# A feed-forward, attention, feed-forward layer on one core: weight loads on another queue, later residual reloads, transposes moved into the first pair, and score rows cut three and two

**Profiler page.** One profiled execution on the slowest core, in us unless ns is written; L12 is line 12 of the kernel. 1 busy time (PEld: TensorE's weight loads), 2 busy tenths in 40 slices (PEclk: granted clock), 3 DMA queues, 4 the chain that ended last, 5 costly groups with the idle time before them and its releaser, 6 DMA issues. The chain is left out here.

```text
span 2113.0 us, 47384 instructions
## 1 busy us (share of the span) xinstructions
PE 2031.4 (96%) x14400; PEld 1896.4 (90%) x14400; DVE 1640.6 (78%) x3849; ACT 1316.0 (62%) x3222; POOL 1094.7 (52%) x1072
## 2 busy tenths in 40 slices
PE   6879999999999999999999999999999999999768
PEld 6878999999999999999999999999999999998668
DVE  7767788788777778887887777777878887777675
ACT  5656666666666666666666666666666666666453
POOL 4465555555455455555554555455555555554143
PEclk9989999999999999999999999999999999999979
DMA  5562111111212111111321111112231111111053
GB/s 183 197 214 76 51 50 45 43 44 42 84 52 72 45 50 50 50 45 47 84 69 53 50 39 40 50 50 69 69 85 42 45 37 50 46 34 50 21 192 109
DMA packets 106393, 143.81 MB, mean 68 GB/s; under 512 B 10608, under 2 KB 71536, under 8 KB 105456
## 3 DMA queue, kind: packets, MB, share of 16 engines
q1 hardware_dynamic: 104624, 137.01, 22.9%
q10 hardware_dynamic: 1728, 6.29, 0.9%
HBM read 71.96 MB, written 20.97 MB: 44 GB/s over the span
## 5 line engine op out<-in xcount | busy, mean ns | idle before, releaser
L1116 ACT ACTIVATE probs<-ps_s,neg_max 128x512 f32<-128x512 f32 (+3 forms) x768 | 442.7, 585 | 242.6 <-DVE neg_max L1235 242.5
L1123 ACT ACTIVATE pt_hi<-ps_s 128x512 fp32r<-128x512 f32 (+3 forms) x768 | 349.3, 493 | 356.1 <-PE ps_s L1400 355.8
L1047 POOL TENSOR_TENSOR qk_lo<-qk_raw,qk_hi 128x512 fp32r<-128x512 f32 x256 | 327.6, 1291 | 457.1 <-ACT qk_hi L1100 456.9
L1242 DVE TENSOR_TENSOR pt_lo<-ps_s,pt_hi 128x512 fp32r<-128x512 f32 (+3 forms) x768 | 402.8, 552 | 205.6 <-ACT pt_hi L1123 199.9
L1400 PE MATMUL ps_s<-idn,probs 128*128 128x128 f32 x2304 | 338.7, 274 | 2.5 <-ACT probs L1116 2.4
L1392 PE MATMUL ps_s<-qk_hi 128*128 128x512 f32 (+3 forms) x768 | 283.8, 370 | 4.9 <-DVEq L1314 2.5
L1400 PEld LDWEIGHTS ps_s<-idn,probs 128*128 128x128 f32 x2304 | 266.2, 140 | 16.9 <-ACT probs L1116 4.1
L1411 PE MATMUL ps_c<-pt_hi,v_hi 128*128 128x512 f32 (+3 forms) x768 | 268.8, 350 | 11.7 <-DVE pt_lo L1242 11.7
L1392 PE MATMUL ps_s<-qk_lo,qk_hi 128*128 128x512 f32 (+3 forms) x768 | 267.6, 348 | 0.0
L1411 PE MATMUL ps_c<-pt_hi,v_lo 128*128 128x512 f32 (+3 forms) x768 | 266.0, 346 | 0.0
L1411 PE MATMUL ps_c<-pt_lo,v_hi 128*128 128x512 f32 (+3 forms) x768 | 265.8, 346 | 0.0
(11 more groups left out here) (134 smaller groups left out, 5700.4 us busy)
## 6 DMA issues: line engine op xcount, KB each, us to landing
qk_raw<-rot SPq DMA_DIRECT2D x256, 128.0 KB, 2.3
qk_raw<-qk_raw SPq DMA_DIRECT2D x128, 128.0 KB, 2.2
raw_q<-in_L_attn_Wq_dram SPq DMA_DIRECT2D x34, 256.0 KB, 2.6
raw_k<-in_L_attn_Wk_dram SPq DMA_DIRECT2D x34, 256.0 KB, 2.5
raw_v<-in_L_attn_Wv_dram SPq DMA_DIRECT2D x33, 256.0 KB, 2.8
raw_o<-in_L_attn_Wo_dram SPq DMA_DIRECT2D x32, 256.0 KB, 2.8
x<-x SPq DMA_DIRECT2D x16, 512.0 KB, 4.0
ffn_gu_raw<-_L_ffn_gate_up_proj_dram SPq DMA_DIRECT2D x8, 512.0 KB, 7.4
```

Of the source, the lines that this page charges most:

```text
L1047: pool.tensor_tensor(qk_lo[:, kind, h, toks], qk_raw[:, kind, h, toks], f(qk_hi[:, kind, h, toks]), ALU.subtract).then_inc(qk_lo_done, 1)
L1116: act.activation(probs[:, s % 2, CH * c:CH * c + k], ps_s[score_bank(ci)][:, 0:k], ACT.Exp, bias=neg_max[:, s % 4:s % 4 + 1], scale=-1.0 i ...
L1123: act.activation(pt_hi[i // 4][:, 4 * c:4 * c + k // P, P * (i % 4):P * (i % 4) + P], ps_s[score_bank(ci)][:, 0:k].rearrange("p (j q) -> p ...
L1242: dve.tensor_tensor(pt_lo[i // 4][:, at[0], at[1]], ps_s[score_bank(ci)][:, 0:k].rearrange("p (j q) -> p j q", q=P), f(pt_hi[i // 4][:, at ...
```

**Old kernel.**

| | before |
|---|---|
| median of three runs | 2113.3 us (2111.43 to 2115.1) |
| profiled execution: its time, its span | 2114.92 us, 2113.0 us |
| TensorE busy (matmul) | 2031.4 us, 96% |
| VectorE busy | 1640.6 us, 78% |
| ScalarE busy | 1316.0 us, 62% |
| GpSimd busy | 1094.7 us, 52% |
| mean granted clock of TensorE | 0.987 |

**Reference program.**

```python
x = x + 0.5 * ffn(layernorm(x), gate_up, down)   # token t goes to expert t % 4; silu(gate) * up, then down; inner width 256
x = x + attention(layernorm(x), Wq, Wk, Wv, Wo)  # 16 heads of 128, rotary embedding on q and k, causal softmax
x = x + 0.5 * ffn(layernorm(x), gate_up, down)   # the same weights again
```

**Modification.** Four things are done.

1. The first attention loads are split. The four weights are issued by ScalarE in step (k, e) = (1, 3); the rope table, the first transposed batch and the mask stay with SyncE at (2, 0), which no longer waits there for the last normalisation. The scaling of the query weights and the first splits of weights move one step later.
2. SyncE reloads the residual of step n - 1 behind the store of step n, where it did so for step n behind the store of step n; the stores signal on two semaphores by the parity of e.
3. The transposes of the last two batches' results move. The second half of batch 2's goes from step (3, 2) to step (3, 3), and batch 3's four go into steps 0 and 1 of the first pair, into other banks; their stores are made in halves.
4. A row of five key blocks (i = 4) is cut into 3 and 2 blocks, where it was 4 and 1. The score matmuls, maxima, exponentials, transposes and splits follow `first_block`.

```diff
+LAST_TURN = (4, 7)
+FIRST_LOADS = (1, 3)
-QUERY_SCALED = (2, 1)
-WEIGHT_HI = {(2, 1): 0, (2, 2): 1, (2, 3): 2}
-WEIGHT_LO = {(2, 2): 0, (2, 3): 1, (3, 0): 2}
+QUERY_SCALED = (2, 2)
+WEIGHT_HI = {(2, 2): 0, (2, 3): 1, (3, 0): 2}
+WEIGHT_LO = {(2, 3): 0, (3, 0): 1, (3, 1): 2}
...
+    def turn_bank(k, j):
+        return ps_t[j % 2] if k < B else banks[LAST_TURN[j % 2]]
...
+        def store_turned(b, kt, count):
+            sp.wait_ge(xo_lo_done, count)
+            sp.sem_inc(sp_own, 1)
+            sp.dma_start(xnt[b, 0][:, kt], f(xo_hi[:, kt])).then_inc(xnt_half[kt], 16)
+            sp.dma_start(xnt[b, 1][:, kt], f(xo_lo[:, kt])).then_inc(xnt_half[kt], 16)
...
-                    sp.wait_ge(xn_done, 2 * B)
                     sp.wait_ge(dn_lo_done, E)
                     sp.wait_ge(xnt_stored, 32 + XNT_STORED_CREDIT)
                     sp.sem_inc(sp_own, 1)
                     ahead["loads"]()
...
-                sp.dma_start(by_token(dst, k)[:, :, e], x_out[:, :, e]).then_inc(stored, 16)
-                if not is_last(k):
-                    sp.wait_ge(stored, 16 * n + 16)
-                    if post:
-                        sp.wait_ge(xn_out_done, n + 1)
-                    sp.sem_inc(sp_own, 1)
-                    load_residual(k + 1, e)
...
+                store(n, k, e)
+                if n and not (is_last(k) and e):
+                    next_residual(n - 1, (n - 1) // E, (n - 1) % E)
...
+                if att and (k, e) == FIRST_LOADS:
+                    act.wait_ge(xn_done, 2 * B)
+                    act.sem_inc(act_own, 1)
+                    ahead["loads"]()
                 if att and is_last(k) and e == E - 1:
+                    turn_out_hi(k, (2, 3))
+                    normalise_out(n - 3, 0)
                     for kind in range(2):
                         ahead["qk_high"](0, 0, kind, 0, None)
+                    normalise_out(n - 2, 1)
...
-            act.wait_ge(xnt_stored, 32 * (B - 1) + XNT_STORED_CREDIT)
-            turn_out_hi(B, range(2))
-            att["rest"]["act_turn"] = lambda: turn_out_hi(B, range(2, 4))
+            def turn_last(kt):
+                act.wait_ge(xnt_half[kt], 32)
+                turn_out_hi(B, (2 * kt, 2 * kt + 1))
+            att["rest"]["act_turn"] = turn_last
...
-            turn_out(B, range(2), (xo_lo_done, 4 * B - 5))
-            att["rest"]["pe_turn"] = lambda: turn_out(B, range(2, 4), None)
+            att["rest"]["pe_turn"] = lambda kt: turn_out(B, (2 * kt, 2 * kt + 1), (xo_lo_done, 4 * B - 4))
...
+def first_block(s, c):
+    return 3 if s % NT == 4 and c == 1 else 4 * c
...
-    return [(first + c, c, min(CH, P * (i + 1) - CH * c)) for c in range(i // 4 + 1)]
+    return [(first + c, c, min(P * (i + 1), P * first_block(s, c + 1)) - P * first_block(s, c)) for c in range(i // 4 + 1)]
...
-            load_raw("q", 0)
-            load_raw("k", 0)
-            load_xt(0, 0)
             sp.dma_start(cs[:, :, :, :], rope).then_inc(rope_in, 16)
-            load_raw("v", 0)
-            load_xt(0, 1)
+            for half in range(2):
+                load_xt(0, half)
             sp.dma_start(msk[:, :], mask).then_inc(const_in, 16)
-            load_raw("o", 0)
...
+        def loads():
+            for w in "qkvo":
+                load_raw(act, w, 0)
...
-                if kind_of_body == "first" and s == 0:
-                    rest["pe_turn"]()
+                if kind_of_body == "first" and s < KT:
+                    rest["pe_turn"](s)
```

More of the change, by code:

```diff
@@ L179, in ffn_programs @@
     xn_out_done = signal("xn_out_done")
-    stored = signal("stored")
+    stored = [signal(f"stored{parity}") for parity in range(2)]
     xnt_stored = signal("xnt_stored")
+    xnt_half = [signal(f"xnt_half{kt}") for kt in range(KT)]
     sp_own = signal("sp_own")
@@ L228, in _, with store, next_residual @@
             load_residual(0, e)
+        def store(n, k, e):
+            sp.wait_ge(y_added, n + 1)
+            sp.sem_inc(sp_own, 1)
+            sp.dma_start(by_token(dst, k)[:, :, e], x_out[:, :, e]).then_inc(stored[e % 2], 16)
+        def next_residual(n, k, e):
+            sp.wait_ge(stored[e % 2], 16 * (n // 2) + 16)
+            if post:
+                sp.wait_ge(xn_out_done, n + 1)
+            sp.sem_inc(sp_own, 1)
+            load_residual(k + 1, e)
+        def store_turned(b, kt, count):
+            sp.wait_ge(xo_lo_done, count)
+            sp.sem_inc(sp_own, 1)
+            sp.dma_start(xnt[b, 0][:, kt], f(xo_hi[:, kt])).then_inc(xnt_half[kt], 16)
+            sp.dma_start(xnt[b, 1][:, kt], f(xo_lo[:, kt])).then_inc(xnt_half[kt], 16)
         for k in range(B):
@@ L239, in _ @@
                     ahead["loads"]()
-                if post and e == out_step(k) + 1 and not is_first(k):
+                if post and e == out_step(k) + 1 and not is_first(k) and not is_last(k):
                     sp.wait_ge(xo_lo_done, 4 * k)
@@ L245, in _ @@
                     sp.dma_start(xnt[k - 1, 1], f(xo_lo[:, :, :])).then_inc(xnt_stored, 16)
-                sp.wait_ge(y_added, n + 1)
-                sp.sem_inc(sp_own, 1)
-                sp.dma_start(by_token(dst, k)[:, :, e], x_out[:, :, e]).then_inc(stored, 16)
-                if not is_last(k):
-                    sp.wait_ge(stored, 16 * n + 16)
-                    if post:
-                        sp.wait_ge(xn_out_done, n + 1)
-                    sp.sem_inc(sp_own, 1)
-                    load_residual(k + 1, e)
-                if att and is_last(k):
-                    if e == 1:
+                if att and is_last(k) and e == E - 1:
+                    store_turned(k - 1, 0, 4 * k - 2)
+                    ahead["shift"](0, e)
+                    store_turned(k - 1, 1, 4 * k)
+                store(n, k, e)
+                if n and not (is_last(k) and e):
+                    next_residual(n - 1, (n - 1) // E, (n - 1) % E)
+                if att and is_last(k) and e < E - 1:
+                    if e == 2:
                         ahead["second_weights"]()
                     ahead["shift"](0, e)
-        sp.wait_ge(stored, 16 * B * E)
+        for parity in range(2):
+            sp.wait_ge(stored[parity], 8 * B * E)
         for c in range(NCH):
@@ L265, in _ @@
         if post:
[L267 to L271, removed]
+            for kt in range(KT):
+                store_turned(B - 1, kt, 4 * B - 2 + 2 * kt)
     @block.gpsimd
@@ L308, in body @@
             for e in range(E):
-                if post and not (is_first(k) and e == 0):
+                late = att and is_last(k) and e == E - 1
+                if post and not (is_first(k) and e == 0) and not late:
                     root_out(E * k + e - 1, (e - 1) % E)
@@ L319, in body @@
                         ahead["rotate"](0, idx)
+                if late:
+                    root_out(E * k + e - 1, (e - 1) % E)
         for c in range(NCH):
@@ L378, in turn_out_hi @@
                 act.wait_ge(xo_turned, 4 * k - 3 + j)
-                act.activation(xo_part(xo_hi, j), ps_t[j % 2][:, :], ACT.Copy).then_inc(xo_hi_done, 1)
+                act.activation(xo_part(xo_hi, j), turn_bank(k, j)[:, :], ACT.Copy).then_inc(xo_hi_done, 1)
         def sigmoid(n, e):
@@ L414, in body @@
                 if post and e == out_step(k):
-                    if not is_first(k):
+                    if not is_first(k) and not is_last(k):
                         turn_out_hi(k, (2, 3))
-                    for before in range(e):
-                        normalise_out(E * k + before, before)
+                    if not is_last(k):
+                        normalise_out(E * k, 0)
                 if e == 2 and k + 2 < B:
@@ L422, in body @@
                         fetch_input(k + 3, 0, 2 * k + 5)
-                if post and not 0 < e <= out_step(k) and not (is_first(k) and e == 0):
+                if post and not 0 < e <= out_step(k) and not (is_first(k) and e == 0) and not (is_last(k) and e == 3):
                     normalise_out(n - 1, (e - 1) % E)
@@ L450, in _ @@
         if att:
-            for idx in range(2):
-                ahead["v_copy"](0, idx)
             for n in range(3, 5):
                 ahead["weight_first"](n)
+            ahead["v_copy"](0, 0)
+            normalise_out(E * B - 2, E - 2)
+            ahead["v_copy"](0, 1)
             normalise_out(E * B - 1, E - 1)
@@ L528, in turn_out_lo @@
                 dve.wait_ge(xo_hi_done, 4 * k - 3 + j)
-                dve.tensor_tensor(xo_part(xo_lo, j), ps_t[j % 2][:, :].rearrange("p (e q) -> p e q", q=P),
+                dve.tensor_tensor(xo_part(xo_lo, j), turn_bank(k, j)[:, :].rearrange("p (e q) -> p e q", q=P),
                                   f(xo_part(xo_hi, j)), ALU.subtract).then_inc(xo_lo_done, 1)
@@ L570, in body @@
                 if att and is_last(k):
-                    for idx in (2 * e, 2 * e + 1):
-                        ahead["products"](0, idx)
+                    ahead["products"](0, 2 * e)
+                    if e == E - 1:
```

(86 more changed lines are left out.)

**Effect.** Run time went down by 0.9%.

The changed kernel takes 2093.59 us (median of four runs, 2093.03 to 2097.01) against 2114.16 us before: a ratio of 0.991, 95% interval 0.9898 to 0.9921, or 20.6 us less. The profiled execution happens to be the longest of the four: 2097.01 us, with a span of 2095.2 us against 2113.0.

The account below looks back on a forecast made before the run. The prediction took TensorE to bound the attention pairs. From 2113.3 us it took 9 (rows), 5 (query weights' wait) and 2 (last transposes) to reach 2097 us, with 2089 to 2108 eight times in ten.

Parts of the forecast that it names:

- The rows: Attention pairs, rows of five key blocks: 384 and 256 columns save 51 ns a pass, 9.8 us, 9 counted.
- The passage into the attention: First feed-forward stage, 80 to 100 us: earlier weight loads on ScalarE's queue and later scaling remove VectorE's wait, 5 us.
- the wait is what holds the stage: First feed-forward stage: VectorE's 6.6 us for late query weights leads to TensorE's longest wait of 6.1 us.
- The last transposes: Last transposes, spread over two steps: the remaining 1.7 us of TensorE's wait, 2 us with the waits around them.
- The slower side: First pair: transposes wait for store halves, hold up scores; shorter passes become VectorE waits; 2120 us; chance of slower 0.03.

**Why the prediction was right, and where it was off.**

The prediction gave 2097 us with a range of 2089 to 2108; 2093.59 us was measured, 20.6 us less than before where 16 were forecast.

**Main cause.** Two of the four parts account for the whole gain. With the three-and-two rows and the later residual reloads alone the kernel took 2092.2 us, a ratio of 0.9895 (0.9879 to 0.9912); the whole change has 0.991 (0.9898 to 0.9921). The rows alone took 9.5 us off, the reloads alone 13.7 us. The rows win where TensorE is the limit, in the pairs. The reloads win before the first pair: each had stood in SyncE's program behind the landing of the store just issued (7.6, 3.5 and 9.2 us in three steps), and the first attention loads and shifts behind it.

**The rows: right in mechanism and size.** The prediction said that a score pass of 128 columns costs nearly what one of 256 costs, so that 384 and 256 columns are cheaper than 512 and 128 by 51 ns a pass, 9.8 us over 3 passes and 64 rows, of which it counted 9. The rows alone took the kernel from 2114.49 to 2104.95 us, 9.5 us less; each of the thirty middle pairs became 0.30 us shorter. In the trace matmuls of 128 columns follow each other at 0.11 us and those of 256 at 0.12 us, and the weight loads of the narrow ones also start 0.11 us apart; that the load is what sets that step fits, but was not tried by itself. Cutting rows of six blocks three and three as well gained nothing inside the interval (2094.4 us), as it should if only the narrow pass is dear and evenness has no worth.

**The passage into the attention: right in sign, mis-sized, and the term that carries it was missing.** The prediction saw VectorE wait 6.6 us for the first query weights and credited the move of the loads to ScalarE's queue and the later scaling with 5 us. That the wait is what holds the stage failed as a step. The later scaling alone took that wait away and left the kernel at 2112.19 us, a ratio of 0.9993 (0.9983 to 1.0003): what was won at 90 us was lost by 130 us, in 4.0 us of waits for residuals and 5.2 us behind the shifts of the first queries and keys. All of these are issued by SyncE, and SyncE stood in each step until the store it had just issued had landed, so that it could reload the buffer: 7.6 and 3.5 us before the weights' loads, 9.2 us behind them. The later reloads, which let the loads and shifts go out 8.7 and 15 us earlier, were part of the change, and the prediction gave them no term. Alone they brought the first exponential from 147.1 to 134.8 us and the time from 2114.49 to 2100.75 us. In the sum the passage had 5 + 2 = 7 us; the whole gain of 20.6 less the 9.5 of the rows leaves 11. In part it was luck that the sum came within 3.4 us: beside the reloads, the two parts to which it credited 7 us add nothing that the runs show.

**The last transposes: 2 us credited, none found.** In the changed kernel the first pair takes 58.9 us with all of them inside it; in the kernel that has only the rows and the reloads it takes 55.9 us, and its first exponential comes 0.9 us later. The times of the two kernels overlap within the intervals, so it is not shown that the move costs anything, and it was not run alone; it does not carry the gain.

**The parts overlap.** With all but the later reloads the kernel took 2096.97 us, 15.4 us less than before and only 3.4 us more than with them, though the reloads alone were worth 13.7. So the reloads are enough for the gain at the passage, but not the only way to most of it: without them, moving the weights to ScalarE's queue, the later scaling and the moved transposes win some 6 us beyond the rows, near the 7 us credited to them. That sum of 16 us thus fits the kernel without the reloads (15.4 us); which of its parts wins the 6 us stays open. These gains do not add to that of the reloads.

**The slower side** that the prediction named, the transposes holding up the first pair by 12 us and the shorter passes turning into waits, did not come: the pair grew by 2.2 us from before, and TensorE stayed busy for 1590.95 of 1600 us in the middle pairs.

Between a store that SyncE issued at 79.61 us, which landed at 83.04 us, and the reload behind it at 83.13 us it issued nothing, and the weights' load followed the reload at 83.70 us. The Trainium skill, "DMA: Bandwidth & Descriptors", section "Anatomy of one DMA — SWDGE (gpsimd) path", where it describes transfers issued by GpSimd, says that DMA engines do not wait on semaphores, and that such a wait happens on the issuing sequencer before dispatch. The trace agrees, here on SyncE.

**What to carry to other kernels.**

When an engine waits for a transfer, look first at what the issuing engine was doing before it issued it: a wait for a store's landing in that program holds up every later transfer, and the first consumer that shows it need not be the only one. Here, moving that consumer later shifted the wait to the next ones and gained nothing; putting a step between the store and the reload of its buffer let all of them come earlier, for 13.7 us. Moving the loads to another engine's queue has a price as well: in one kernel here that engine computed nothing for 3.6 us while it issued them. And when rows are cut into chunks for TensorE, price each width by the step between matmul starts in a full stretch: here a piece of 128 columns cost nearly as much as one of 256, so 384 and 256 beat 512 and 128.

**What the runs showed of the hardware that was not expected.**

- The DMA engines carried more at once: with the later reloads alone the DMA engines' busy share between 80 and 100 us rose to 0.94 at 346 GB/s (0.81 and 275 before) and yet the first exponential came 12.3 us earlier.
- A store's landing varied with what else was under way: SyncE got from a store to the reload waiting for it in 3.5 us at 80 us, in 7.6 us at 71 us, right behind the two stores of a transposed batch, and in 9.2 us at 91 us, among the attention's loads.
- The time that issuing a transfer takes on the issuing engine varied too: four weight loads on ScalarE took 0.39 to 0.53 us each in the changed kernel, and 0.39, 1.30, 1.37 and 1.36 us in the kernel that lacks only the later reloads, where a transposed batch was still being stored.
